# Turning the spread attention output in another PSUM bank than the value products

**Trace summary.** How to read it: one execution, slowest core, us unless ns; L and a number is a source line. 1 busy time by engine, 2 the same in 40 slices (tenths; PEclk the granted TensorE clock), 3 DMA queues, 4 the chain that set the end, 5 groups by cost and what they waited for, 6 DMA issues and landing times.

```text
span 1150.3 us, 32864 instructions
## 1 busy us (share of the span) xinstructions
PE 926.9 (81%) x10494; PEld 679.1 (59%) x10494; DVE 808.7 (70%) x2110; ACT 664.4 (58%) x1609; POOL 646.8 (56%) x1020
## 2 busy tenths in 40 slices
PE   4677777777777677999998889887878877868997
PEld 2355555555555466877776677664545444546886
DVE  5467777777676668888897788766566655548775
ACT  1266666665666553455565788663555554545775
POOL 8756667675666347760276776177557641323443
PEclk9999999999999888999999899999999998979999
DMA  6874456675556311132342111136445440044551
GB/s 143 173 148 114 106 125 150 142 162 115 122 122 168 116 32 49 66 114 81 92 113 70 37 29 31 35 65 139 105 102 119 114 100 17 2 169 150 186 200 37
DMA packets 81454, 119.63 MB, mean 104 GB/s; under 512 B 16720, under 2 KB 62704, under 8 KB 80288
## 3 DMA queue, kind: packets, MB, share of 16 engines
q1 hardware_dynamic: 66704, 85.24, 30.0%
q0 software_dynamic: 9472, 27.27, 8.3%
q10 hardware_dynamic: 5136, 5.31, 2.3%
HBM read 80.75 MB, written 36.18 MB: 102 GB/s over the span
## 4 chain that ended last, share of the span: by engine, by line
PE 57%; DVE 16%; issue 13%; ACT 6%; POOL 5%; DMA 2%; ACTq 0%; SPq 0%; DVEq 0%; POOLq 0%
DVE heads_neg_max L776 5%; PE heads_ps_pv L994 5%; PE heads_ps_max L972 4%; PE cross_ps_max L962 3%; PE experts_ps_gu L2500 3%; PE heads_ps_exp L976 3%; PE cross_ps_pv L994 3%; DVE cross_neg_max L776 2%; PE cross_ps_max L972 2%; PE experts_ps_gu L2502 2%; PE experts_ps_gu L2501 2%; PE experts_ps_y L2521 2%; PE experts_ps_y L2522 2%; PE experts_ps_hT L2508 2%; ACT heads_E L846 2%
## 5 line engine op out<-in xcount | busy, mean ns | idle before, releaser
L776 DVE TENSOR_REDUCE heads_neg_max<-heads_ps_max 128x8 f32<-128x1024 f32 x128 | 156.5, 1223 | 110.5 <-PE heads_ps_max L972 109.8
L846 ACT ACTIVATE heads_E<-heads_ps_exp 128x1024 f32<-128x1024 f32 x128 | 131.0, 1023 | 136.4 <-PE heads_ps_exp L976 134.8
L994 PE MATMUL heads_ps_pv<-heads_E,heads_V 128*32 128x128 f32 x2048 | 86.9, 289 | 78.8 <-issue 47.7
L776 DVE TENSOR_REDUCE cross_neg_max<-cross_ps_max 128x8 f32<-128x1024 f32 x64 | 78.4, 1225 | 73.8 <-PE cross_ps_max L972 73.6
L846 ACT ACTIVATE cross_E<-cross_ps_exp 128x1024 f32<-128x1024 f32 x64 | 65.5, 1024 | 92.5 <-PE cross_ps_exp L976 92.5
L994 PEld LDWEIGHTS heads_ps_pv<-heads_E,heads_V 128*32 128x32 f32 x2048 | 52.1, 112 | 108.1 <-issue 60.9
L972 PE MATMUL heads_ps_max<-QK 48*128 48x128 bf16 x1024 | 83.5, 228 | 21.8 <-DVE heads_neg_max L776 11.1
L2194 POOL DMA_INDIRECT experts_gathered<-experts_y_dram,experts_index x64 | 62.7, 979 | 66.5 <-DMA experts_y_dram<-experts_y_sb 46.3
L972 PEld LDWEIGHTS heads_ps_max<-QK 48*128 48x128 bf16 x1024 | 60.2, 99 | 50.9 <-issue 21.8
L2416 ACT ACTIVATE experts_act_out<-experts_ps_gu 128x256 f32<-128x256 f32 x110 | 42.3, 384 | 82.3 <-PE experts_ps_gu L2502 81.3
L976 PE MATMUL heads_ps_exp<-QK 50*128 50x128 bf16 x1024 | 81.6, 225 | 0.6 <-ACT heads_E L846 0.6
(11 more groups left out here) (323 smaller groups left out, 3146.2 us busy)
## 6 DMA issues: line engine op xcount, KB each, us to landing
experts_share<-experts_cT_dram SPq DMA_DIRECT2D x7, 2304.0 KB, 8.7
heads_qk_parts<-heads_parts POOLq DMA_DIRECT2D x32, 384.0 KB, 4.2
QK<-heads_qk_parts SPq DMA_DIRECT2D x64, 192.0 KB
QK<-heads_qk_parts SPq DMA_DIRECT2D x64, 128.0 KB
cross_qk_parts<-cross_parts POOLq DMA_DIRECT2D x16, 384.0 KB, 4.5
QK<-cross_qk_parts SPq DMA_DIRECT2D x32, 192.0 KB
experts_xs_dram<-load_stats SPq DMA_DIRECT2D x26, 192.0 KB, 2.5
experts_xs<-experts_xs_dram SPq DMA_DIRECT2D x78, 64.0 KB
```

The source lines that it names most:

```text
L776: nc.vector.tensor_reduce(neg_max[(t.k + MA) % 2][:, :, heads_of(v)], ps_max[:].rearrange("q a (h k) -> q a h k", h=HU), AX.X, ALU.max, ne ...
L846: nc.scalar.activation(E[:, :, heads_of(v), :], ps_exp[:].rearrange("k a (h q) -> k a h q", h=HU), ACT.Exp, scale=scale).then_inc(exp_done, 1)
L994: last = nc.tensor.matmul(ps_pv[TILE * i:TILE * (i + 1), v * S:(v + 1) * S], V[p][:, j, window:window + TILE], E[:, half, h, :], start=hal ...
```

**Old kernel.**

- profiled execution: 1152.37 us
- its span: 1150.3 us
- TensorE busy: 926.9 us (81%)
- VectorE busy: 808.7 us (70%)
- ScalarE busy: 664.4 us (58%)
- GpSimd busy: 646.8 us (56%)
- mean granted TensorE clock: 0.963

**Reference program.**

```python
q = query @ Wq.T + bq          # the same for k, v
energy = jnp.einsum('bqhd,bkhd->bhqk', q, k) / math.sqrt(HEAD_DIM)
energy = jnp.where(mask == 0, jnp.float32(-10000000000.0), energy)   # layer 1 only
attn = jax.nn.softmax(energy, axis=-1)
out = jnp.einsum('bhqk,bkhd->bqhd', attn, v).reshape(b, sq, EMBED)
return out @ Wo.T + bo
```

**Modification.** The turned output goes to the second half of the bank `ps_out` (columns 256 to 511, which nothing used) in place of `ps_pv`. The value products of pair 0 wait for ScalarE's copy of the spread output (`spread_ready`) in place of VectorE's normalisation. Two waits are new: the turn waits for ScalarE's read of the turned output in `ps_out`, and the reciprocal for the output product into it. ScalarE's three copies between its two exponentials change order: turned output, spread output, shifts, where it was shifts, spread output, turned output.

```diff
-        o_spread = ps_pv[:, 0:2 * S].rearrange("q (h d) -> q h d", d=SLOT)
+        o_spread = ps_out[:, 2:4, :].rearrange("q u (h d) -> q (u h) d", d=SLOT)
...
                     dve.wait_ge(spread_turned, t.batch(1, 0))
+                    need(dve, y_made, t.batch(1, -1))
                     nc.vector.reciprocal(recip[:], o_spread[:, :, HD]).then_inc(recip_ready, 1)
...
-                if nxt:
-                    q = (t.k + MA - 1) % 2
-                    act.wait_ge(shiftT_made, t.batch(1, MA))
-                    need(act, shift_placed[q], t.group(32, 32))
-                    nc.scalar.copy(shiftT[q][:], ps_shiftT).then_inc(shiftT_ready, 1)
-                if prev:
-                    act.wait_ge(pv_done, t.batch(PAIRS, 0))
-                    need(act, spread_turned, t.batch(1, -1))
-                    nc.scalar.copy(oT_spread[:].rearrange("d u q -> d (u q)"), ps_pv[:, 0:2 * S]).then_inc(spread_ready, 1)
                 if t.has(2, NB_ALL + 1):
...
                     act.wait_ge(oT_made, t.batch(1, -1))
                     need(act, y_made, t.batch(1, -2))
                     nc.scalar.activation(oT[:], ps_out[:, 0, :], ACT.Identity, bias=bv[of][:, 0:1]).then_inc(oT_ready, 1)
+                if prev:
+                    act.wait_ge(pv_done, t.batch(PAIRS, 0))
+                    need(act, spread_turned, t.batch(1, -1))
+                    nc.scalar.copy(oT_spread[:].rearrange("d u q -> d (u q)"), ps_pv[:, 0:2 * S]).then_inc(spread_ready, 1)
+                if nxt:
+                    q = (t.k + MA - 1) % 2
+                    act.wait_ge(shiftT_made, t.batch(1, MA))
+                    need(act, shift_placed[q], t.group(32, 32))
+                    nc.scalar.copy(shiftT[q][:], ps_shiftT).then_inc(shiftT_ready, 1)
...
                     pe.wait_ge(v_ready, t.group(1, 1))
-                    need(pe, o_ready, t.batch(1, -back))
+                    need(pe, spread_ready, t.batch(1, -back))
...
                 pe.wait_ge(spread_ready, t.batch(1, 0))
+                need(pe, oT_ready, t.batch(1, -1))
                 for i in range(2):
-                    last = nc.tensor.transpose(ps_pv[:, i * S:(i + 1) * S], oT_spread[:, i, :], ident[:])
+                    last = nc.tensor.transpose(ps_out[:, 2 + i, :], oT_spread[:, i, :], ident[:])
                 last.then_inc(spread_turned, 1)
```

**Effect.** The kernel now needs 8.4% less time.

The changed kernel takes 1060.46 us (median of 4 runs, 1057.46 to 1062.24) where the kernel before takes 1156.53 us on the same chip: ratio 0.9165, 95% interval [0.9134, 0.9195], 96 us less. The profiled execution took 1062.24 us.

What follows compares the result with a forecast made beforehand. The prediction took a TensorE-VectorE chain to bound the attention steps, a shorter step lying close to both engines' own work. About 70% of 113 us idle time, 80 us, comes off: 1156 - 80 = 1076 us, range 1050 to 1106.

Steps and rivals of the forecast that it cites:

- The step: Attention stages: products start when the projection ends, next scores follow; the 5.47 us step shrinks to about 4.35 us.
- The term that was mis-sized: TensorE's idle time before the first-pair value products in the attention stages: about 70% of 113 us, 80 us, comes off.
- the tie of TensorE and VectorE: Attention stages: both engines finish almost together, so not all idle time comes off; no size of its own.
- The slow side: Attention: idle time ends with ScalarE's value-tile copy; reciprocal's wait adds 28 us over 96 steps, 1184 us; chance 0.03.

**Why the prediction was right, and its gain too small.**

**The main cause.** The kernel gained 96 us, 1156.53 to 1060.46 us, because the first-pair value products of each attention step no longer wait until VectorE has normalised the output of the batch before. That output lay in the PSUM bank that the products write, so TensorE, done with its projection, stood still through the end of VectorE's second maximum and its shift, reciprocal and product: 78.8 us of idle time in the two attentions of layer 0 and 34.6 us in that of layer 1. With the turned output in another bank this idle time is 0.5 and 0.0 us. That the wait is the cause was shown by putting it alone back into the changed kernel: TensorE idled 82.9 and 41.4 us again, with VectorE's normalisation as the releaser, and the kernel took 1189.44 us.

**What else the change does carries none of it.** With ScalarE's three copies back in their old order the changed kernel took 1063.29 us, and with the new order alone the kernel before took 1164.16 us beside 1160.93. The bank by itself gives nothing either, as the kernel with the new bank and the old wait showed (1189.44 us): it only lets the wait be dropped. Its second half is free in these steps, though not in the whole kernel: in the changed kernel the shared-head attention of layer 1 last writes to it at 735.5 us, before the first turn of the masked attention at 751.8 us. On two engines in one bank the Trainium skill (PSUM — Partial Sum Buffer, PSUM bank collisions raise a hardware error) says that accesses to one bank and group of 32 partitions at once collide even at disjoint columns, and that semaphores should guard by bank and not by address. No run here shows a collision. The two waits that the change adds (the turn for ScalarE's read, the reciprocal for the output product) are of that kind, and the trace shows what they cost: the turn waits 1.8 us in all, and that for ScalarE's copy of the spread output; the reciprocal waits for the output product 4 times in the attentions of layer 0, 4.3 us, and 3 times in that of layer 1, 7.1 us, where in the kernel before it had waited 9.2 and 10.2 us for the turn.

**The step.** The prediction said that the products would start when the projection ends, partly under the second maximum, that the next scores would follow at once, and that VectorE's tail would end just as the next maximum could start, so that a step of 5.47 us would take about 4.35 us. In the changed kernel's timeline the products start at 283.61, right behind the projection of 283.30, the next scores at 284.19, and VectorE goes from the residual sum (284.73, 0.29 us) into the next maximum at 284.94: a step of 4.19 us; the next one took 4.83. From the first to the last normalised output the mean step of the attentions of layer 0 fell from 352.6 / 63 = 5.60 to 297.9 / 63 = 4.73 us, that of layer 1's from 197.7 / 31 = 6.38 to 161.2 / 31 = 5.20 us.

**The term that was mis-sized.** The prediction took 70% of the 113 us of idle time, 80 us, and forecast 1076 us. It judged this share and did not add it up from rows, so that it came near is in part luck. It was too small: the span lost 90.2 us, 80% of it, and the timed median 96 us. The masked attention of layer 1 gave back all: it lost 36.5 us where 34.6 us of idle time had been. Its step is longer by the mask products (6.32 us before), and VectorE had idled 1.70 and 0.79 us before its two maxima there, so it had room for a shorter step. The attentions of layer 0 gave 54.7 of their 78.8 us; there VectorE had idled mainly before the first maximum of a step (1.57 and 1.18 us in two steps of the kernel before), and the second followed its work without a gap.

**Where the rest went.** The prediction named transfers, GpSimd and the tie of TensorE and VectorE as what would take some of it back. The changed kernel's waits show the transfers and the tie. TensorE's wait for the shift rows' transfers rose from 6.3 to 17.7 us, that of the scores for VectorE's maxima from 11.1 to 16.3 us, and waits of 4.1 us for the residual sum and 2.2 us for VectorE's shift are new: 11.4 + 5.2 + 4.1 + 2.2 = 23 us, all in the attentions of layer 0, where 78.8 - 54.7 = 24 us are missing. The chain of waits of the changed kernel (start us, us, what), in a stretch where the experts' weights are loaded too:

```profile
211.83 6.59 DMA QK<-heads_shiftT
218.42 0.24 issue
218.67 0.21 PE heads_ps_max L973
```

Here a shift transfer took 6.59 us to land, and TensorE waited 1.38 us for it. The windows of the changed kernel (window: us, busy us of PE, PEld, DVE, ACT and POOL, clock, DMA share, GB/s):

```profile
62.00:110.00 48.00, 44.77 (x852) 32.18 (x848) 43.55 (x100) 38.32 (x79) 36.08 (x66) 1.00 0.67 154
110.00:160.00 50.00, 40.38 (x758) 28.94 (x759) 42.54 (x92) 35.49 (x73) 39.49 (x73) 1.00 0.67 140
160.00:230.00 70.00, 61.48 (x1066) 43.90 (x1058) 60.64 (x123) 52.15 (x105) 56.07 (x94) 0.93 0.84 172
```

Crowded transfers alone do not explain these waits. The transfer engines are busiest from 160 to 230 us (0.84 of their time), but TensorE waited there only 1.4 us for shift transfers; 7.5 of the 11.4 us fall between 110 and 160 us, at a share of 0.67, and none between 62 and 110 us at the same share. ScalarE's later shift copy is not what makes them either: with the copy first again they were 20.0 us. Their cause stays open; no run took the weight loads away.

**The slow side.** The prediction's way to a slower kernel was that the idle time really ends with ScalarE's copy of the value tiles, which the profile names as a releaser, and would stay. It did not. In the kernel before that copy is made in every second step only (start us, us, instruction; ScalarE, VectorE, TensorE):

```profile
309.34 0.36 ACT L896 COPY heads_V<-heads_ps_xv 128x256 f32<-128x256 f32 x1
309.51 0.29 DVE L811 TENSOR_TENSOR heads_o_tok<-heads_ps_pv,heads_recip 128x128 f32<-128x128 f32 x1
309.90 0.64 PE L994 MATMUL heads_ps_pv<-heads_E,heads_V 128*32 128x128 f32 x16 [1.05 <-ACT heads_V L896]
```

The copy ended at 309.70 and the normalised output at 309.80, the later of the two, just before the products at 309.90. In the step before there was no such copy, and TensorE idled as long (1.14 us). The trace had put part of an unnamed wait down to the copy. In the changed kernel the wait for the copy still stands and TensorE idles only 0.5 us before these products over the whole run.

**What to carry to other kernels.**

When a profile puts a gap down to "issue", or to an engine that had already finished, look in the code for the other semaphores of that instruction, and for a wait that guards a bank and not data: here a buffer's second user kept TensorE idle for 113 us, while half of another bank lay unused in those steps. Such a gap is worth its length only where the engines that follow have room: layer 1's attention, where VectorE had idled before both maxima, gave back all of its 34.6 us, those of layer 0 gave back 54.7 of 78.8. Putting the one wait back into the changed kernel is a cheap way to tell it from everything else the change does.

**What the runs showed of the hardware that was not expected.**

VectorE's busy time grew from 808.7 to 823.2 us at the same 2110 instructions. Part of it is a pair of operations, the layer norm's, which from 70 to 340 us took 0.58 to 0.79 us in the kernel before, and in the changed one up to 1.37 us. The timelines of VectorE and GpSimd, kernel after, in the step of 4.83 us:

```profile
286.27 1.37 DVE L306 TENSOR_SCALAR heads_xn<-x_sb,norm_mean,norm_rstd 128x128 f32 x2
287.57 1.21 DVE L776 TENSOR_REDUCE heads_neg_max<-heads_ps_max 128x8 f32<-128x1024 f32 x1
```

```profile
285.87 0.91 POOL L697 DMA_DIRECT2D heads_qk_parts<-heads_parts  x1 [0.74 <-POOL heads_parts L693]
286.81 0.74 POOL L711 TENSOR_TENSOR x_sb<-x_sb,heads_bo 128x256 f32 x1
```

The pair overlaps GpSimd's issue of a transfer (to 286.78) and its next operation, and the second maximum follows it only at 287.57. In the kernel before, the same transfer was issued (301.76 to 302.67) while VectorE took statistics and started a maximum. The Trainium skill (SBUF — State Buffer, Who interferes with whom) says that VectorE and GpSimd share a pair of ports as an exclusive lock, that a `tensor_scalar` can be an operation that takes it, and that a reduction never does. The trace fits that (1.37 us for the pair beside GpSimd's work, 1.21 us for the maximum beside it, as ever), but it does not show the lock, and no run moved GpSimd's work to prove it.

More of the growth in the attentions of layer 0 is VectorE's shift, which took 0.18 us in most steps of either kernel. Its busy time there grew from 22.4 to 27.6 us, that of the layer norm's pair from 25.0 to 27.3 us. In the kernel before the longest shift took 1.67 us; in the changed one four took 1.99 to 2.24 us, each in a step in which GpSimd also split a piece of the experts' weights (VectorE and GpSimd, kernel after):

```profile
156.66 1.99 DVE L804 TENSOR_TENSOR heads_neg_max<-heads_neg_max 128x16 bf16<-128x16 f32 x1
```

```profile
157.33 1.27 POOL L249 TENSOR_TENSOR experts_gate_up_lo<-experts_whole,experts_gate_up_hi 128x512 fp32r<-128x512 f32 x1
```

The likely reading, not tried, is that both are a cost of the new timing and not of new work: a shorter step moves one engine's operations under another's.
